# Attention over a graph on TensorE: scores and values in 64 by 64 tiles

**Trace summary.** One profiled execution on the slowest core, in us unless ns is written; L12 is line 12 of the kernel. 1 busy time (PEld: TensorE's weight loads), 2 busy tenths in 40 slices (PEclk: granted clock), 3 DMA queues, 4 the chain that ended last, 5 costly groups with the idle time before them and its releaser, 6 DMA issues.

```text
span 2954.3 us, 47251 instructions
## 1 busy us (share of the span) xinstructions
PE 2864.6 (97%) x17712; PEld 1090.0 (37%) x17728; DVE 1920.5 (65%) x2154; ACT 1852.1 (63%) x1800; POOL 1745.5 (59%) x796
## 2 busy tenths in 40 slices
PE   7879999998999899999999999999999999999997
PEld 3335555554444323333333333333333333333332
DVE  7883333333444477768767877786776776777775
ACT  2442222222222388878878887887887887888785
POOL 0200000000222389979988988997987998898895
PEclk9989999999999999999999999999999999999999
DMA  7136555552000200100010010010010001001000
GB/s 217 66 104 231 191 195 190 195 192 94 29 29 29 72 5 5 43 26 4 26 40 8 12 40 19 8 40 26 4 44 26 4 26 40 8 15 40 19 1 22
DMA packets 95094, 176.10 MB, mean 60 GB/s; under 512 B 27728, under 2 KB 44112, under 8 KB 93904
## 3 DMA queue, kind: packets, MB, share of 16 engines
q1 hardware_dynamic: 94928, 173.83, 17.9%
HBM read 127.14 MB, written 46.66 MB: 59 GB/s over the span
## 4 chain that ended last, share of the span: by engine, by line
PE 72%; POOL 16%; DVE 5%; issue 3%; ACT 2%; DMA 1%; SPq 0%; POOLq 0%; DVEq 0%; ACTq 0%
PE bank L1292 20%; PE score L1256 16%; POOL work L514 16%; PE score L1141 15%; PE score L1220 6%; PE score L1270 4%; PE score L1208 3%; PE score L1276 3%; DVE work L1056 2%; PE score L1112 2%; ACT score L693 1%; PE score L1126 1%; PE bank L1126 1%; PE bank L1301 1%; DVE nodes L853 1%
## 5 line engine op out<-in xcount | busy, mean ns | idle before, releaser
L514 POOL TENSOR_TENSOR work<-work 128x1024 f32<-128x1024 f32 x672 | 1584.0, 2357 | 186.9 <-DVE work L1056 103.4
L693 ACT ACTIVATE score<-score,small 128x1024 f32<-128x1024 f32 x1024 | 1183.1, 1175 | 309.0 <-PE score L1256 308.6
L1056 DVE TENSOR_TENSOR work<-score,wide 128x1024 f32<-128x1024 f32 x736 | 884.3, 1221 | 202.6 <-ACT score L693 170.1
L1256 PE MATMUL score<-wide 64*128 64x512 f16 x6144 | 761.2, 378 | 14.0 <-DVE work L1056 11.3
L1292 PE MATMUL bank<-work,nodes 128*64 128x512 f32 x2944 | 732.5, 601 | 0.0
L496 POOL TENSOR_TENSOR wide<-wide 128x512 bf16 (+1 forms) x64 | 66.4, 1039 | 769.7 <-issue 576.1
L1256 PEld LDWEIGHTS score<-wide 64*128 64x128 f16 x6144 | 253.5, 94 | 684.3 <-issue 254.1
L1141 PE MATMUL score<-wide,work 128*128 128x512 f16 x2048 | 487.0, 378 | 13.8 <-DVE wide L857 13.8
L1006 DVE SCALAR_TENSOR_TENSOR work<-score,work 128x1024 f32<-128x1024 f32 x256 | 313.6, 1225 | 209.8 <-ACT score L693 208.8
L692 ACT ACTIVATE wide<-score,small 128x1024 f32<-128x1024 f32 x288 | 347.1, 1205 | 35.4 <-PE score L1270 31.7
L1292 PE MATMUL bank<-wide,nodes 128*64 128x512 f32 x1152 | 295.6, 592 | 0.0
(11 more groups left out here) (114 smaller groups left out, 1815.5 us busy)
## 6 DMA issues: line engine op xcount, KB each, us to landing
work<-in_adj_dram SPq DMA_DIRECT2D x128, 512.0 KB, 4.3
adjt_dram<-work SPq DMA_DIRECT2D x32, 512.0 KB, 5.0
wide<-adjt_dram SPq DMA_DIRECT2D x32, 512.0 KB, 3.4
nodes<-in_x_dram SPq DMA_DIRECT2D x8, 1024.0 KB, 13.1
work<-in_x_dram SPq DMA_DIRECT2D x32, 256.0 KB, 3.6
x_dram<-nodes SPq DMA_DIRECT2D x32, 256.0 KB, 3.8
q_dram<-wide SPq DMA_DIRECT2D x32, 256.0 KB, 2.0
wide<-q_dram SPq DMA_DIRECT2D x32, 256.0 KB, 2.6
```

The lines of the kernel that those rows point to most:

```text
L514: nc.gpsimd.tensor_tensor(pool_sum, pool_sum, prob[:, shared_place(k) % PB, :, :], ALU.add).then_inc(pool_added, 1)
L693: nc.scalar.activation(sc, sc, ACT.Exp, bias=neg_shift, scale=alpha).then_inc(s_exp, 1)
L1056: nc.vector.tensor_tensor(prob[:, place % PB, :, :].rearrange("p h (t n) -> p h t n", t=TB), score[at % SB][:, :, :].rearrange("p h (t n) ...
L1256: last = nc.tensor.matmul(score[buf][:, e, :], keys[rows, ks, r, kt * P:(kt + 1) * P], qs[r][rows, s, :], start=n == 0, stop=n == 2 and kt ...
```

**Old kernel.**

| what | us |
|---|---|
| median of 3 runs (2953.61 to 2954.83) | 2953.74 |
| the profiled execution | 2956.13 |
| its span | 2954.3 |
| TensorE matmul busy (PE) | 2864.6 (97%) |
| VectorE busy (DVE) | 1920.5 (65%) |
| ScalarE busy (ACT) | 1852.1 (63%) |
| GpSimd busy (POOL) | 1745.5 (59%) |

**Reference program.**

```python
h = relu(layernorm(x)); x = x + L0(h, adj)      # graph layer with exp(s_i + t_j) weights
h = relu(layernorm(x)); x = x + L1(h, adj)      # masked attention, where the change acts
# L1, N = 4096 nodes, 8 heads of 64, width 512:
adj = maximum(adj, eye(n))
keys, queries, values = (einsum('nj,hjk->hnk', h, W) for W in (Wks, Wqs, Wvs))
atts = einsum('hqk,hmk->hqm', queries, keys) / 64 ** 0.5
atts = softmax(atts - 1e16 * (1 - adj), axis=-1)
return einsum('hqm,hmk,hko->qo', atts, values, Wo)
```

**Modification.** Scores are made in four tiles of 64 by 64 (head by half of the keys), where they were made in two of 64 by 128. The values are split into halves of 64 keys: rows 0 to 63 gather into bank 6, rows 64 to 127 into bank 7, two heads each, so again four tiles of 64 by 64. ScalarE copies bank 6 as before, VectorE copies bank 7 (`copy_lower`), and VectorE adds the two (`both_halves`). Bank 7 being taken, the denominators of a pair get a slot of the ring ("sums", after the scores of the next pair's step 3), and ScalarE copies them to SBUF (`rden`), where reciprocal and division now work. Two empty slots keep the ring's length divisible by six: 138 slots a block where there were 132. Own tiles are others, and where one would fall into the first slot of a group it changes places with its neighbour (`order`). The queries have two buffers where there were four. The masks of TensorE stay 128 by 64, outputs 128 by 128.

```diff
-OWN = (5, 9, 11, 15, 17, 19, 25, 29, 31)
+OWN = (5, 9, 13, 15, 19, 21, 25, 27, 31)
...
         for k in range(STEPS):
             ring.append(("scores", k))
             if k in after:
                 ring.append(("output", after[k]))
+            if k % NT == SUM_UP:
+                ring.append(("sums", (k // NT - 1) % PAIRS))
+            if k in (NT + 22, 3 * NT + 22):
+                ring.append(("nothing", None))
...
+        second = {k for at, (kind, k) in enumerate(ring) if kind == "scores" and at % TOGETHER == 1}
+        order = list(range(STEPS))
+        for r in range(PAIRS):
+            for kt in OWN:
+                k = r * NT + kt
+                if k not in second:
+                    other = k - 1 if k - 1 in second else k + 1
+                    order[k], order[other] = order[other], order[k]
...
+            def copy_denominators(qb, r, src):
...
+                act.wait_ge(den_done, 1 + PAIRS * qb + r + 1)
+                act.wait_ge(ot_done, 1 + PAIRS * qb + r)
+                nc.scalar.copy(rden, src).then_inc(den_copied, 1)
...
+            def copy_lower(qb, r):
+
+                dve.wait_ge(o_whole, PAIRS * qb + r)
+                dve.wait_ge(pv_done, PB + STEPS * qb + (r + 1) * NT)
+                nc.vector.tensor_copy(lower, bank[7]).then_inc(lower_copied, 1)
+
+            def both_halves(qb, r):
+                dve.wait_ge(lower_copied, 1 + PAIRS * qb + r + 1)
+                dve.wait_ge(o_copied, 1 + PAIRS * qb + r + 1)
+                nc.vector.tensor_tensor(ot[:, r, :], ot[:, r, :], lower, ALU.add).then_inc(o_whole, 1)
...
                     for e in range(2):
                         rows = slice(e * HD, (e + 1) * HD)
-                        last = nc.tensor.matmul(score[buf][:, e, :], keys[rows, ks, r, kt * P:(kt + 1) * P],
-                                                qs[r][rows, s, :], start=n == 0, stop=n == 2 and kt not in OWN)
+                        for f in range(2):
+                            cols = slice(f * HD, (f + 1) * HD)
+                            last = nc.tensor.matmul(score[buf][cols, e, :], keys[rows, ks, r, kt * P + f * HD:kt * P + (f + 1) * HD],
+                                                    qs[r % 2][rows, s, :], start=n == 0, stop=n == 2 and kt not in OWN)
...
-                for e in range(2):
-                    last = nc.tensor.matmul(bank[6][e * HD:(e + 1) * HD, :],
-                                            nodes[:, kt, (2 * r + e) * HD:(2 * r + e + 1) * HD],
-                                            p[:, e, :], start=kt == 0, stop=kt == NT - 1)
+                for f in range(2):
+                    rows = slice(f * HD, (f + 1) * HD)
+                    for e in range(2):
+                        last = nc.tensor.matmul(bank[6 + f][e * HD:(e + 1) * HD, :],
+                                                nodes[rows, kt, (2 * r + e) * HD:(2 * r + e + 1) * HD],
+                                                p[rows, e, :], start=k % NT == 0, stop=k % NT == NT - 1)
                 last.then_inc(pv_done, 1)
 
-            def denominators(qb, r):
-                pe.wait_ge(ot_done, PAIRS * qb + r + 1)
+            def denominators(qb, r, buf):
                 pe.wait_ge(sums_joined, 1 + PAIRS * qb + r + 1)
                 for e in range(2):
-                    last = nc.tensor.matmul(bank[7][e * HD:(e + 1) * HD, :], onesf[:, 0:HD], own_sum[:, e, :], start=True, stop=True)
+                    last = nc.tensor.matmul(score[buf][e * HD:(e + 1) * HD, 0, :], onesf[:, 0:HD], own_sum[:, e, :], start=True, stop=True)
                 last.then_inc(den_done, 1)
```

**Forecast.** TensorE was taken to bound the kernel. Missing turns save 7 us a block, 56 us over eight blocks, less 5 to 10 us for waits on GpSimd: 2904 us, range 2882 to 2945.

**Effect.** Slower: a run takes 2.7% more time than it did.

The changed kernel takes 3033.43 us (3033.21 to 3036.72), the kernel before 2953.68 in the same runs: ratio 1.0272, 95% interval 1.0255 to 1.029. The forecast had been 2904 us, in a range of 2882 to 2945.

A forecast was written before the change was run, and what follows sets the result against it.

The forecast's parts named there:

- VectorE gains a copy and an addition, ScalarE a copy, each near 0.6 us, and all of that fits: Beside TensorE, for each pair: VectorE's copy and addition and ScalarE's copy, near 0.6 us each, would fit.
- 5 to 10 us of waits: Between masked groups, GpSimd's three additions need 7.1 us against TensorE's 6.7; 5 to 10 us taken off the gain.
- The turns: TensorE's pauses between score and value shapes, 0.28 us a group, vanish in about 25 groups: 7 us a block.
- a masked group keeps two turns: On TensorE, 36 of 69 groups hold a 128 by 64 mask and keep two turns.
- The rival named in the prediction: Twice as many TensorE matmuls held by issue: 150 us more, about 3100 us; chance of slower by over 0.2%: 0.17.

**Why the prediction was wrong.**

The prediction was that scores and values of one tile shape save TensorE's pauses between shapes, 7 us in each of eight blocks, and that the new work of the other engines fits beside it. The kernel should have gained 50 us and lost 80.

**The main cause.** The new way of emptying the banks holds TensorE up: added on top of the new ring, and with the old tile shapes, it costs 59 us. Three kernels that differ step by step from the one before show where the time goes:

| kernel | us | step | a block | of it waits | other pauses |
|---|---|---|---|---|---|
| before | 2953.7 | | 239.5 | 1.0 | 18.3 |
| other own tiles and query loads, old ring | 2945.9 | -8 | 238.6 | 0.0 | 18.5 |
| and the ring of 138 slots | 2984.1 | +38 | 243.6 | 4.7 | 18.7 |
| and two banks copied, added, denominators copied from the ring | 3042.8 | +59 | 250.9 | 12.1 | 18.6 |
| and tiles of 64 by 64: the change | 3033.4 | -9 | 249.8 | 15.5 | 14.1 |

The last three columns are us, means of six blocks, each from its first output product to that of the next block, by the starts in TensorE's timeline. Every block has 220.2 us of columns, at 0.2133 us for 512 of each tile in turn; what stands between is a wait where it is over 0.25 us, and a pause otherwise. The largest step, 59 us, is the new work of VectorE and ScalarE together with the denominators' place in the ring.

The same timelines tell at which steps of a pair the waits lie (us a block, in the trace of each kernel; a pair has the steps 0 to 31, the division comes behind the mask of step 14 and the low part behind that of step 17):

| kernel | where the values of a pair begin | scores of steps 17 to 21 | elsewhere |
|---|---|---|---|
| the ring of 138 slots alone | 1.8 | 0.3 | 2.6 |
| and the new emptying, old tile shapes | 4.8 | 4.7 | 2.7 |
| the change | 5.3 | 5.2 | 5.0 |
| the change, GpSimd's additions on 32 columns of a head | 5.3 | 0.4 | 3.7 |
| the change, three VectorE operations on 64 columns | 5.3 | 3.6 | 3.7 |
| the change, without the copy of bank 7 | 1.8 | 5.2 | 6.9 |

So the new emptying adds 3.0 us a block (24 us in eight) where the values of a pair begin, and 4.4 (35 us) in the scores behind the division and the low part.

**"VectorE gains a copy and an addition, ScalarE a copy, each near 0.6 us, and all of that fits": the step that failed.** The copies do take 0.59 and 0.68 us. The addition takes 2.00, and the division and the low part, which moved from PSUM to SBUF with the denominators, went from 0.68 to 2.09 and 1.39; that move was not in the sum at all. VectorE's new work in a pair is 4.8 us (0.68 + 2.00 + 1.41 + 0.71), not 1.2. The cause of the lengths is shown: with GpSimd's additions cut to 32 columns of a head the same operations took 0.68 us, and with GpSimd at work even 64 columns took 1.53 at the median, where 0.22 was the fastest. VectorE stands until the GpSimd addition that is running, 2.36 us long, ends: in the changed kernel the addition, the division and the low part each ended 0.54 to 0.56 us after the end of one, in all 32 pairs but the last, behind which GpSimd has no more to add.

The Trainium skill has the rule in "SBUF — State Buffer", section "Who interferes with whom": a VectorE instruction with two inputs in SBUF contends with a GpSimd instruction that reads SBUF, while one with at most one SBUF input, outside the modes that use two ports, does not. The trace agrees: the masks, with one input in PSUM, kept 1.21 us.

The masks queue behind these operations, and TensorE behind the masks. The changed kernel's timeline around a division (L1076; L1107 are masks, L537 GpSimd's additions):

```profile
2025.92 7.38 POOL L537 TENSOR_TENSOR work<-work 128x1024 f32<-128x1024 f32 x3
...
2031.92 1.93 DVE L1076 TENSOR_TENSOR wide<-work,wide 128x512 f32<-128x512 f32 x1
2032.73 0.83 PE L1316 MATMUL score<-wide 64*64 64x512 f16 x12
2033.78 3.58 DVE L1107 TENSOR_TENSOR work<-score,wide 128x1024 f32<-128x1024 f32 x3
...
2035.04 0.84 PE L1316 MATMUL score<-wide 64*64 64x512 f16 x12 [1.49 <-DVE work L1107]
```

GpSimd's third addition ends at 2033.30 and the division 0.55 us later. The second 12 score matmuls should follow 0.64 us after 2032.73; they start after 2.31, when the mask of 2033.78 is done. With short additions on GpSimd the waits in these scores fell from 5.2 to 0.4 us a block, and the kernel took 2986.7 us, 47 less. GpSimd's own load went too in that run, so 47 us is an upper bound for the collision. But the waits where the values of a pair begin stayed, and in the changed kernel the masks stood only 2.7 us in all (after 1300 us) for GpSimd's buffers. The forecast had set aside 5 to 10 us of waits for GpSimd's additions being too slow for TensorE; what they cost came through VectorE's operations. With the three operations cut to 64 columns, which still waited 1.5 us, 26 us came back.

Putting the addition's second input into PSUM alone brought back only 3 us: it is the division and the low part that TensorE waits behind. Leaving out the copy of bank 7 and TensorE's wait for it gave 10, as other waits took most of its place.

**What was not seen: where two pairs meet.** The extra slots were taken as costless. They cost 38 us with shapes, banks and copies as before. A slot for the denominators shifts the steps by one, so that at two of the four changes of pair in a block the last values of a pair and the first of the next fall into one group, with no scores between them; with the old work of copying, the second then started 0.92 us late, behind ScalarE's copy. In the changed kernel a copy by VectorE, queued behind a mask, is waited for as well:

```profile
1884.48 1.04 PE L1356 MATMUL bank<-work,nodes 64*64 64x512 f32 x8
1885.26 1.22 DVE L1107 TENSOR_TENSOR work<-score,wide 128x1024 f32<-128x1024 f32 x1 [0.66 <-ACT score L730]
1885.58 0.58 ACT L690 COPY work<-bank 128x512 f32<-128x512 f32 x1 [0.35 <-PE bank L1356]
...
1886.40 0.68 DVE L1041 COPY wide<-bank 128x512 f32<-128x512 f32 x1
...
1887.19 1.09 PE L1356 MATMUL bank<-work,nodes 64*64 64x512 f32 x8 [1.67 <-issue]
```

The values of 1884.48 have 0.85 us of columns; the next start after 2.71. ScalarE is done at 1886.16, VectorE at 1887.08. These two places make 1.8 of the 4.7 us of waits that the ring alone brought to a block, some 14 of its 38 us. The three groups more, 69 for 66, lengthened the pauses by only 0.2 us a block. The other 2.9 us are waits of up to 0.8 us at other steps; what causes them was not settled.

**The turns: right mechanism, too large.** A turn is the pause at a change of tile shape. Scores and values of one shape run into each other with 0.01 to 0.06 us between them, as forecast, and between scores and values of two shapes the pause had been 0.10 to 0.16 us. The Trainium skill's "TensorEngine Tiling (Array Packing)", section "Tiling Modes", has the rule that a change of mode drains the engine. The trace agrees in that the pause stands at changes of shape. But the term was 7 us a block, and the pauses fell by 4.5 (18.6 to 14.1). Between scores and values they fell by 8.1, but mask and values had had one shape (128 by 64) and now do not: 0.46 us from mask to values became 0.56, in 36 groups 3.5 us of each block. That a masked group keeps two turns was right in number, but the one back to the scores had moved between mask and values. The denominators' turns took 0.6 us more. And the gain did not reach the end: with the turns gone the waits grew by 3.4 us a block (12.1 to 15.5). The scores' waits for VectorE's masks rose from 20.5 to 32.3 us in the stretch from 1400 to 2900 us, so TensorE reached earlier what VectorE had not yet done. So 9 us were left of a forecast 56.

**The rival named in the prediction, for the case that the kernel got slower, was wrong too.** It said that twice as many matmuls would be held by their issue and cost 150 us; 24 of them took 1.29 us for 1.28 of columns.

**What to carry to other kernels.**

A busy engine gains from fewer pauses only while nobody behind it becomes late: before taking work off it, add what the change puts on the engines that free its buffers, with the place of their operands. Where GpSimd runs nearly without a break (208 of 240 us here), VectorE's two-input operations should keep one input in PSUM, those above all that stand in front of what TensorE waits for. And one extra slot in a ring taken in groups shifts everything behind it: look at which two steps then meet with no work between them.

**What the runs showed of the hardware.**

Four tiles of 64 by 64 ran abreast at full rate, 54 ns a float16 matmul of 512 columns (1.29 us for 24) and 108 ns a recorded float32 one (1.72 us for 16). A VectorE operation of 64 columns with both inputs in SBUF, 0.22 us at its fastest, took 1.53 us at the median beside GpSimd's additions of 2.36 us; with one input in PSUM 512 columns took 0.68 us beside them. Two products of one shape (128 by 64) but different types, float8 masks and float32 values, followed one another with a pause of 0.03 us; with a change of shape it was 0.13.
